# Two heads per step on 64-row stacks, with the row maxima added by a matmul of its own

## The chip, the cores and the metric

The kernel runs on the 8 cores of one Trainium2 chip. Each core takes 2 of the 16 batch entries and the cores don't talk to each other. The metric is the device time of the slowest core in microseconds (us), lower is better.

## What is computed

A gated cross-attention block and a quantised feed-forward step, cut to what matters here:

```python
xn = layernorm(x)                                  # x: 16 x 256 x 256
q = heads(xn @ Wq.T + bq); k = heads(ctx @ Wk.T + bk); v = heads(ctx @ Wv.T + bv)   # 16 heads of 16
scores = q @ k.T / 4;  scores = where(mask == 0, -1e9, scores)
attn = softmax(scores);  a = (attn @ v) @ Wo.T + bo
x = x + tanh(g_xattn) * a
x = x + tanh(g_ffn) * int8_matmul(quantise(layernorm(x)), quantise(rhs))
```

The mask of the inputs is all ones, but the kernel has to look at it: it counts the zeros and takes one of two arms.

## The kernel before

**Layout.** A head has only 16 features, and q and k are each split into a high and a low part (written by ScalarE, L385, and by VectorE, L508), so that matmuls in fp32r give the four products high*high, low*high, high*low and low*low. For this, DMAs copy the parts into stacks: `q_stack` and `k_stack` hold for each head 7 rows for each of the 16 features (4 of them used) and below them, in row 112, one more: ones in `k_stack`, minus the row maximum in `q_stack`. A score matmul thus contracts over 113 rows. GpSimd has to fill both stacks first, with 1.0 or 0.0, because 3 rows in 7 are never written: 16 memsets of 128x1024 (L284).

**One head.** Scores are computed twice. `scores_by_query` (L743) gives 128 queries x 256 keys twice, in one of three PSUM banks `s1`; VectorE reduces them to minus the row maximum (L537). After four heads (a group, 8 of them) TensorE transposes the maxima (L776), ScalarE copies them to `max_row` (L414), and a small DMA on the queue of SP brings them into row 112 of `q_stack` (L237). `scores_by_key` (L761) then gives keys x queries with the maximum already subtracted, in one of three banks `s2`; ScalarE takes the exponential to `probs` (L403). `values` (L789) multiplies four heads at once, each in its own 32 columns of the array, in two parts of 8 instructions, and ScalarE copies the result to `strips` (L419).

**Order.** Every engine follows a list written out by hand. A loop over slots n issues `scores_by_query(n)`, then `scores_by_key(n - 10)` (LAG = 10), the maxima of a group at slot 4g+5, `values` at slots 4g+17 and 4g+18, and the projections of v (L686) and the work on `rhs` in slots 1 to 7. Ahead of it stand 52 matmuls that keep the array busy, the projections of k and q (L661) of both batch entries, the transposes of the normalised x (L699) and `count_zeros` (L725). VectorE has the normalisation (L503), the low parts, `find_zeros` (L523) and `quantise_rhs` (L528 to L532) there. The queue of SP issues first all loads, then the DMAs of `k_stack` (L230) and `q_stack` (L211), between them the first three of L237; the first two of q go by GpSimd's queue. In the last slots come the transposes of strips (L802), of attn (L811) and the output projection (L831), and after the loop the rest of the second entry and the feed-forward.

**The arms.** `pe.If(has_zero != 0)` holds the slots with the mask, all unrolled, and the arm without it stands behind them as `Else`. What follows the slots stands once, behind both.

Of the kernel before, what the change touches and what calls it, by code (L numbers as in the profile page):

```python
# [20 lines left out]
SPREAD = 7  # L21
SHIFT_ROW = SPREAD * R
KROWS = SHIFT_ROW + 1
# [5 lines left out]
S1_BANKS = 3  # L29
S2_BANKS = 3  # L30
PROBS = 3 * G
VOFF = 7
STRIP_AHEAD = 0
LAG = 10
# [6 lines left out]
WARM = 52  # L41


def build(nc, x, ctx_t, mask, params, wq, wk, wv, wo, bo, rhs_t, out):
    with ExitStack() as stack:
# [11 lines left out]
        neg_ident = sb("neg_ident", [P, T, T, P], BF16)  # L57
        ones = sb("ones", [P, P])
# [40 lines left out]
        qs = each("q_stack", [P, 2, H // 2, S], F32R)  # L99
        ks = each("k_stack", [P, H // 2, 2, S], F32R)  # L100
        va = each("v_ones", [P, T, H, STRIP])
        neg_max = each("neg_max", [P, H // G, G, T])
# [24 lines left out]
        max_row = [sb(f"max_row{i}", [G * T, P], F32R) for i in range(2)]  # L127
# [6 lines left out]
        s1 = [pb(f"s1_{i}", [P, T, S]) for i in range(S1_BANKS)]  # L134
        s2 = [pb(f"s2_{i}", [P, T, S]) for i in range(S2_BANKS)]
        pv = pb("pv", [P, 2, S])
        work = pb("work", [P, 2, S])
        warm = nc.const_aps.tensor(1.0, (P, P), BF16)

        k_bank, v_bank = [s1[0], s1[2]], [s2[0], s2[1]]  # L140
        q_bank = [[s1[1][:, 0], s2[1][:, 0]], [pv[:, 0], pv[:, 1]]]
        x_bank, rhs_bank = [s2[2], work], s2[2]

        values_bank = [pv] * (GROUPS - 1) + [s2[1]]
        strip_bank = [s1[0], s1[1], s1[1], s1[1], s2[0]]
        attn_bank = {(0, 0): s1[2][:, 0], (0, 1): s1[2][:, 1], (1, 0): s1[2][:, 0], (1, 1): s2[1][:, 0]}
        o_bank = [work, s1[0]]
        y_bank = [[s2[2][:, 0], s2[2][:, 1]], [s1[1][:, 0], s2[1][:, 0]]]
        ffn_bank = [[s1[2][:, 0], s1[2][:, 1]], [pv[:, 0], s2[0][:, 0]]]

        def centred(t):

            return o_bank[t][:].rearrange("p t s -> p (t s)")[:, 0:D]
# [4 lines left out]
        def mean_column(t):  # L158
            return o_bank[t][:].rearrange("p t s -> p (t s)")[:, D:D + 1]

        names = """wk_loaded wq_loaded wv_loaded wo_loaded params_loaded rows_loaded rhs_loaded
# [3 lines left out]
            mask_flagged flag_counted flag_ready rows_filled  # L165
# [13 lines left out]
        q_high_stacked = sem("q_high_stacked")  # L179
        shift_stacked = [sem(f"shift_stacked{g}") for g in range(GROUPS)]  # L180
        k_stacked = [sem(f"k_stacked{b}") for b in range(B)]

        SLOTS = HEADS + LAG + VOFF - 2

        def max_slot(g):
            return G * g + G + 1

        def values_slot(g):
            return LAG + G * g + VOFF + 1

# [3 lines left out]
        STRIPS = {0: HEADS + 1, 1: HEADS + 1, 2: values_slot(5) + 1}  # L194
# [22 lines left out]
        def _(sp):  # L217
            def tokens(a, b):
                return a[b].rearrange("(t p) d -> p t d", p=P)

            def features(a):
                return a.rearrange("(t p) d -> p t d", p=P)


            def stack_k(b):

# [732 lines left out]
```

## Time and profile before

| what | value |
|---|---|
| median of 3 runs | 76.13 us (74.21 to 78.63) |
| the profiled execution | 74.04 us |
| its span, slowest core (3) | 72.1 us |
| spans of the 8 cores | 69.1 to 72.1 us |
| outside the span | 74.04 - 72.1 = 1.94 us |

The span runs from the first to the last instruction of the core. Busy time of TensorE is spoken of as PE (matmuls) and PEld (weight loads, which run beside matmuls). DVE is VectorE, ACT ScalarE, POOL GpSimd, SPq the queue of SP. The granted clock 1.00 is 2.4 GHz and 0.5 is 1.2 GHz.

### The profile page before, as it was taken

What the parts mean: (1) busy time and instruction counts of PE and PEld (TensorE: products, weight loads), DVE (VectorE), ACT (ScalarE), POOL (GpSimd) and SP (SyncE); (2) the same over time, 40 slices, a digit from 0 to 9 for tenths busy, and PEclk for the clock granted to TensorE, in tenths of its full rate; (3) what the DMA queues carried; (4) which work ended last, traced back from release to release, by engine and by line L of the source; (5) the groups of instructions that cost most, each with busy time, mean ns of one, the idle gap of its engine ahead of it and who ended that gap; (6) DMA issues with size and microseconds to landing.
All of it is one profiled execution on the core that took longest, in us unless ns stands there. A gap on an engine that the chain in (4) does not pass through costs nothing.

```text
span 72.1 us, 1325 instructions; the slowest of 8 cores (69.1 to 72.1 us)
## 1 busy us (share of the span) xinstructions
PE 59.6 (83%) x454; PEld 44.7 (62%) x454; DVE 49.9 (69%) x108; ACT 33.8 (47%) x77; POOL 39.7 (55%) x65
## 2 busy tenths in 40 slices
PE   5996959899067989989970999999999999998800
PEld 5995648676055788876730496755764883986300
DVE  0065999999999969998684366685250089849870
ACT  5100141574000825986870075878759745835400
POOL 5998989899979600000002699999700009342920
PEclk9999999999999999999999559999999999999996
DMA  0789998999635993345921000000000000000044
GB/s 0 215 225 280 246 329 276 244 292 252 196 93 158 302 245 94 93 125 150 115 51 61 0 5 0 2 5 2 9 2 0 0 0 0 0 0 0 0 140 151
DMA packets 7255, 7.86 MB, mean 109 GB/s; under 512 B 848, under 2 KB 6160, under 8 KB 7248
## 3 DMA queue, kind: packets, MB, share of 16 engines
q1 hardware_dynamic: 7008, 7.38, 37.8%
q0 software_dynamic: 96, 0.26, 1.3%
q10 hardware_dynamic: 144, 0.13, 0.5%
q8 instruction: 4, 0.07, 0.4%
q14 instruction: 3, 0.02, 0.1%
HBM read 3.02 MB, written 0.52 MB: 49 GB/s over the span
## 4 chain that ended last, share of the span: by engine, by line
PE 43%; DVE 29%; DMA 16%; ACT 5%; issue 2%; POOL 1%; DVEq 1%; ACTq 0%; POOLq 0%
DMA q_stack<-max_row 11%; PE pv L789 10%; PE s L761 10%; DVE xn L503 7%; PE s L743 6%; DVE rhs_amax L530 6%; DMA x_in<-in_x 5%; PE work L831 3%; PE s L802 3%; DVE q_lo L508 2%; DVE k_lo L508 2%; DVE stats L493 2%; PE s L686 2%; PE s L831 2%; DVE mask_zero L523 2%
## 5 line engine op out<-in xcount | busy, mean ns | idle before, releaser
L537 DVE TENSOR_REDUCE neg_max<-s 128x2 f32<-128x512 f32 x32 | 20.5, 685 | 5.7 <-PE s L743 5.6
L403 ACT ACTIVATE probs<-s 128x512 f32<-128x512 f32 x32 | 17.8, 597 | 2.4 <-PE s L761 2.3
L743 PE MATMUL s<-k_stack,q_stack 113*128 113x256 f32 x64 | 15.3, 330 | 3.0 <-POOL q_stack L284 2.5
L761 PE MATMUL s<-q_stack,k_stack 113*128 113x256 f32 x64 | 13.9, 308 | 2.5 <-DMA q_stack<-max_row 2.4
L743 PEld LDWEIGHTS s<-k_stack,q_stack 113*128 113x128 f32 x64 | 10.5, 202 | 6.4 <-issue 3.7
L761 PEld LDWEIGHTS s<-q_stack,k_stack 113*128 113x128 f32 x64 | 10.3, 200 | 4.2 <-DMA q_stack<-max_row 2.8
L789 PE MATMUL pv<-probs,v_ones 128*32 128x256 f32 x112 | 9.2, 408 | 0.0
L341 POOL TENSOR_SCALAR out_bias<-row,gates 128x256 f32<-128x256 f32 x1 | 0.5, 478 | 13.9 <-issue 13.9
L284 POOL MEMSET q_stack<- 128x1024 f32 x8 | 7.6, 995 | 0.1
L284 POOL MEMSET k_stack<- 128x1024 f32 x8 | 7.5, 974 | 0.1
L694 PE MATMUL s<-const-bfloat16-1.0 128*128 128x128 bf16 x64 | 6.4, 290 | 0.8 <-PEq L951 0.8
L367 POOL TENSOR_SCALAR x<-centred,mean 128x256 f32<-128x256 f32 x2 | 2.3, 1160 | 7.8 <-DVE mean L566 7.8
L694 PEld LDWEIGHTS s<-const-bfloat16-1.0 128*128 128x128 bf16 x64 | 6.1, 138 | 0.8 <-issue 0.7
L545 DVE RECIPROCAL den_inv<-s 128x16 f32<-128x16 f32 (+1 forms) x5 | 1.2, 235 | 6.4 <-PE s L802 6.4
L503 DVE TENSOR_SCALAR xn<-x_in,moments,rstd 128x256 f32<-128x256 f32 x4 | 4.8, 1233 | 0.9 <-POOL rstd L294 0.9
L419 ACT ACTIVATE strips<-pv 128x256 f32<-128x256 f32 x7 | 2.7, 385 | 5.4 <-PE pv L789 5.4
L661 PE MATMUL s<-ctx_in,wk_in 128*128 128x256 f32 x16 | 4.1, 390 | 1.0 <-DMA ctx_in<-in_ctx_t 1.0
L361 POOL TENSOR_SCALAR xc<-xb,x_mean 128x256 f32<-128x256 f32 x4 | 4.6, 1152 | 0.2
L686 PE MATMUL s<-wv_in,ctx_in 128*128 128x256 f32 x16 | 4.6, 379 | 0.0
L530 DVE TENSOR_SCALAR rhs_amax<-rhs_amax 128x2 f32<-128x2 f32 x1 | 4.3, 4328 | 0.0
L493 DVE BATCH_NORM_STATS2 stats<-x_in 128x6 f32<-128x256 f32 x4 | 1.5, 412 | 4.1 <-DMA x_in<-in_x 4.1
L294 POOL TENSOR_TENSOR rstd<-var_eps,neg_half 128x2 f32<-128x2 f32 x4 | 2.8, 705 | 2.7 <-DVE var_eps L599 2.2
(118 smaller groups left out, 95.0 us busy)
## 6 DMA issues: line engine op xcount, KB each, us to landing
k_stack<-k_hi SPq DMA_DIRECT2D x4, 256.0 KB, 4.1
k_stack<-k_lo SPq DMA_DIRECT2D x4, 256.0 KB, 4.2
q_stack<-q_lo SPq DMA_DIRECT2D x8, 128.0 KB, 2.6
q_stack<-q_hi SPq DMA_DIRECT2D x6, 128.0 KB, 2.8
x_in<-in_x SPq DMA_DIRECT2D x2, 256.0 KB, 4.6
ctx_in<-in_ctx_t SPq DMA_DIRECT2D x2, 256.0 KB, 5.9
mask_in<-in_mask SPq DMA_DIRECT2D x2, 256.0 KB, 7.2
out<-res SPq DMA_DIRECT2D x3, 128.0 KB, 1.8
```

What stands on the lines that cost most here:

```text
L284: pool.memset(rows.bitcast(F32), value).then_inc(sm["rows_filled"], 1)
L361: pool.tensor_scalar(xc[b][:, t, 0:D], xb[b][:, t], x_mean[b][:, t:t + 1], 0.0, ALU.subtract, ALU.add).then_inc(sm["xc_ready"], 1)
L403: act.activation(probs[:, i % PROBS], s2[i % S2_BANKS][:], ACT.Exp, scale=SCALE).then_inc(sm["probs_ready"], 1)
L503: dve.tensor_scalar(xn[b][:, t], x_in[b][:, t], moments[b][:, t, 0:1], rstd[b][:, t:t + 1], ALU.subtract, ALU.mult).then_inc(sm["xn_ready" ...
L530: dve.tensor_scalar(rhs_amax[:, 1], rhs_amax[:, 0], AMIN, 1.0 / QMAX, ALU.max, ALU.mult).then_inc(sm["rhs_step"], 1)
L537: dve.tensor_reduce(neg_max[b][:, h // G, h % G].unsqueeze(2), s1[i % S1_BANKS][:], AXX, ALU.max, negate=True).then_inc(sm["s1_reduced"], 1)
L661: last = pe.matmul(dst(n), left(d, n), right(d, n), start=(d == 0), stop=(d == DH - 1))
L686: last = pe.matmul(v_bank[b][:, t], ctx_in[b][:, d, t * P:(t + 1) * P], wv_in[:, d], start=(d == 0), stop=(d == DH - 1))
L694: pe.matmul(bank[:, 0, 0:P], warm, warm, start=True, stop=True)
L743: last = pe.matmul(s1[i % S1_BANKS][:, qt], qs[b][0:KROWS, h // (H // 2), h % (H // 2), qt * P:(qt + 1) * P], ks[b][0:KROWS, h % (H // 2), ...
L761: last = pe.matmul(s2[i % S2_BANKS][:, kt], ks[b][0:KROWS, h % (H // 2), h // (H // 2), kt * P:(kt + 1) * P], qs[b][0:KROWS, h // (H // 2) ...
L789: last = pe.matmul(values_bank[g][STRIP * j:STRIP * (j + 1), 0], va[b][:, kt, h + j], probs[:, (G * g + j) % PROBS, kt], start=(kt == 0), ...
```

## The change

- The stacks have 4 rows for each feature and 64 rows for each head. Heads of even number stand in rows 0 to 63, those of odd number in rows 64 to 127 (`place`), so nothing has to be filled and the 16 memsets go. k's stack of 1 MB per entry is copied in two halves, heads 0 to 7 and 8 to 15, in DMAs of 128 KB as those of q; GpSimd's queue takes 6 DMAs of the first entry. Total bytes stay.
- A slot takes two heads at once, in even slots only. Its matmuls alternate between the upper and the lower 64 rows, and between two PSUM banks. VectorE reduces both heads with one instruction over 1024 elements (`s1` has 4 banks now).
- The row maxima are no row of the stack any more. Their transpose (two full 128x128 ones instead of one of 8 columns) is copied to `max_row` as 128x256, and for each head a matmul of 64 rows x 512 columns with a selecting matrix `pick` writes them into the bank, to which the two matmuls of 256 columns add. The DMA L237 is gone.
- `scores_by_key` runs 8 heads behind. `values` is one block of 16 instructions, at slot 4g+14, and waits for the copy of the maxima of group g+2, as both use the bank `mix`.
- The norm of the second x, its transpose, its q and all of v move from ahead of the loop (or from slots 1 to 7) to slots 1 to 8; the transpose of rhs moves to slot 31, its quantisation on VectorE to slot 7.
- The loads are ordered anew (masks and wq earlier, the second x and wv last), and `param` is loaded by ScalarE's queue.
- The arm without the mask stands first, and what follows the slots stands in both arms.

```diff
-S1_BANKS = 3
+S1_BANKS = 4
-LAG = 10
+LAG = 8
+VALUES_AFTER = 14
-WARM = 52
+WARM = 60
...
-        qs = each("q_stack", [P, 2, H // 2, S], F32R)
-        ks = each("k_stack", [P, H // 2, 2, S], F32R)
-        neg_max = each("neg_max", [P, H // G, G, T])
+        qs = each("q_stack", [P, 2, H // 4, S], F32R)
+        ks = each("k_stack", [P, 2, H // 4, S], F32R)
+        neg_max = sb("neg_max", [P, GROUPS, T, P])
+        pick = sb("pick", [P, 2, P], F32R)
...
+        def place(h):
+
+            f, c = divmod(h, H // 2)
+            return f, c // 2, slice(HALF * (c % 2), HALF * (c % 2 + 1))
...
+            sp.dma_start(wq_in[:], features(wq)).then_inc(sm["wq_loaded"], 16)
+            sp.dma_start(mask_in[0][:], tokens(mask, 0)).then_inc(mask_loaded[0], 16)
+            sp.dma_start(mask_in[1][:], tokens(mask, 1)).then_inc(mask_loaded[1], 16)
+            sp.dma_start(ctx_in[1][:], features(ctx_t[1])).then_inc(ctx_loaded[1], 16)
             sp.dma_start(x_in[1][:], tokens(x, 1)).then_inc(x_loaded[1], 16)
...
+            stack_k(sp, 0, 0, k_hi, "k_hi_ready", (0, 1))
+            stack_k(sp, 0, 0, k_lo, "k_lo_ready", (2, 3))
+            stack_q(sp, 0, 0, HIGH[0:1], q_stacked[0][0])
+            stack_q(sp, 0, 0, LOW[0:1], q_stacked[0][0])
...
+            for b in range(B):
+                inverse_root(rstd[b], var_eps[b], sm["var_ready"], b + 1, sm["rstd_ready"])
+                if b == 0:
+                    stack_k(pool, 0, 1, k_hi, "k_hi_ready", (0, 1))
+                    stack_k(pool, 0, 1, k_lo, "k_lo_ready", (2, 3))
+                    stack_q(pool, 0, 0, HIGH[1:2], q_helped)
+                    stack_q(pool, 0, 0, LOW[1:2], q_helped)
...
-            def reduce_scores(i):
-                b, h = divmod(i, H)
-                dve.wait_ge(sm["s1_done"], i + 1)
-                dve.tensor_reduce(neg_max[b][:, h // G, h % G].unsqueeze(2), s1[i % S1_BANKS][:], AXX, ALU.max,
+            def reduce_scores(m):
+                g, c = divmod(m, 2)
+                dve.wait_ge(sm["s1_done"], m + 1)
+                dve.tensor_reduce(neg_max[:, g, :, c:P:HALF].rearrange("p t j -> p j t"), s1_pairs[m % 2][:], AXX, ALU.max,
...
             def scores_by_query(i, masked):
...
                 for qt in range(T):
-                    last = pe.matmul(s1[i % S1_BANKS][:, qt], qs[b][0:KROWS, h // (H // 2), h % (H // 2), qt * P:(qt + 1) * P],
-                                     ks[b][0:KROWS, h % (H // 2), h // (H // 2), :], start=True, stop=not masked)
+                    for j in range(2):
+                        f, c, rows = place(h + j)
+                        last = pe.matmul(s1[(i + j) % S1_BANKS][:, qt], qs[b][rows, f, c, qt * P:(qt + 1) * P],
+                                         ks[b][rows, f, c], start=True, stop=not masked)
...
             def scores_by_key(i, masked):
...
+                if i >= 2:
+                    pe.wait_ge(sm["probs_ready"], i + 2 - S2_BANKS)
+                shift = max_row[g % 2][:].unsqueeze(1).broadcast_to([P, T, S])
+                for j in range(2):
+                    f, c, rows = place(h + j)
+                    pe.matmul(s2[(i + j) % S2_BANKS][:], pick[rows, c % 2], shift[rows], start=True, stop=False,
+                              skip_group_check=True)
                 for kt in range(T):
-                    last = pe.matmul(s2[i % S2_BANKS][:, kt], ks[b][0:KROWS, h % (H // 2), h // (H // 2), kt * P:(kt + 1) * P],
-                                     qs[b][0:KROWS, h // (H // 2), h % (H // 2), :], start=True, stop=not masked)
+                    for j in range(2):
+                        f, c, rows = place(h + j)
+                        last = pe.matmul(s2[(i + j) % S2_BANKS][:, kt], ks[b][rows, f, c, kt * P:(kt + 1) * P],
+                                         qs[b][rows, f, c], start=False, stop=not masked, skip_group_check=True)
...
+            def values(g):
+                pe.wait_ge(sm["probs_ready"], G * g + G)
+                pe.wait_ge(sm["max_row_ready"], min(g + 3, GROUPS))
...
-            with pe.If(has_zero != 0):
+            with pe.If(has_zero == 0):
+                slots(False)
+            with pe.Else():
                 pe.wait_ge(sm["consts_ready"], 4 + T)
                 slots(True)
-            with pe.Else():
-                slots(False)
```

## Rows read from the trace of the kernel before

**Rows 1.** The page's sum by engine, and three engines' slices of 1.8 us.

```profile
PE 59.6 (83%) x454; PEld 44.7 (62%) x454; DVE 49.9 (69%) x108; ACT 33.8 (47%) x77; POOL 39.7 (55%) x65
...
PEclk9999999999999999999999559999999999999996
```

**Rows 2.** Chain that ended last, in order of time: start us, us, what.

```profile
6.29 3.04 DVE xn L503 x2
...
16.06 4.34 DVE rhs_amax L530
...
28.50 2.57 DMA q_stack<-max_row
...
34.16 5.49 DMA q_stack<-max_row
...
46.58 0.23 PE s L761 x2
46.82 0.24 PE s L743 x2
...
48.54 0.61 PE pv L789 x8
...
60.22 1.01 PE s L789 x16
```

**Rows 3.** Timeline ahead of the loop: start us, us, engine, line, [idle before <-releaser].

```profile
1.74 3.62 POOL L284 MEMSET k_stack<- 128x1024 f32 x4
...
14.56 0.86 DVE L508 SCALAR_TENSOR_TENSOR q_lo<-s,param,q_hi 128x256 fp32r<-128x256 f32 x2
...
20.46 0.71 PE L743 MATMUL s<-k_stack,q_stack 113*128 113x256 f32 x4 [2.54 <-POOL q_stack L284]
...
28.73 1.82 ACT L403 ACTIVATE probs<-s 128x512 f32<-128x512 f32 x3 [0.25 <-PE s L761]
```

**Rows 4.** Timeline of core 5: the second xn, and its first matmuls.

```profile
13.04 0.73 DVE L503 TENSOR_SCALAR xn<-x_in,moments,rstd 128x256 f32<-128x256 f32 x2
...
22.19 0.93 PEld L743 LDWEIGHTS s<-k_stack,q_stack 113*128 113x128 f32 x4 [3.93 <-issue]
```

**Rows 5.** Windows: us; busy us (instructions) of each engine; PEclk, DMA share, GB/s.

```profile
6.00:10.00 4.00, 2.75 (x17) 1.94 (x14) 3.71 (x5) 1.04 (x3) 3.94 (x5) 1.00 0.99 273
10.00:14.00 4.00, 3.47 (x18) 2.71 (x18) 3.96 (x11) 0.95 (x2) 3.30 (x5) 1.00 0.96 281
14.00:18.00 4.00, 3.92 (x20) 2.84 (x18) 3.97 (x8) 2.40 (x7) 3.99 (x6) 1.00 1.04 273
...
39.60:44.00 4.40, 4.31 (x26) 3.14 (x30) 2.40 (x5) 2.07 (x4) 3.67 (x7) 0.61 0.01 2
```

**Rows 6.** Timeline of one group in the middle of the loop, and one late exponential.

```profile
44.36 0.27 PE L776 MATMUL work<-ident,neg_max 128*8 128x128 f32 x1
...
46.02 1.57 ACT L403 ACTIVATE probs<-s 128x512 f32<-128x512 f32 x3
...
46.15 1.89 DVE L537 TENSOR_REDUCE neg_max<-s 128x2 f32<-128x512 f32 x3 [0.55 <-PE s L743]
...
47.79 0.27 PE L776 MATMUL work<-ident,neg_max 128*8 128x128 f32 x1
...
50.10 0.30 PEld L761 LDWEIGHTS s<-q_stack,k_stack 113*128 113x128 f32 x2 [0.29 <-ACT probs L403]
```

**Rows 7.** Groups by line and shape: engine, tiles, shapes, count | busy us, mean ns.

```profile
L743 PEld LDWEIGHTS s<-k_stack,q_stack 113*128 113x128 f32 x64 | 10.5, 202 | 6.4 <-issue 3.7 <-DVE neg_max L537 2.1 <-DVE k_lo L508 0.2
L419 ACT ACTIVATE strips<-pv 128x256 f32<-128x256 f32 x7 | 2.7, 385 | 5.4 <-PE pv L789 5.4
L776 PEld LDWEIGHTS work<-ident,neg_max 128*8 128x8 f32 x8 | 0.7, 83 | 2.8 <-DVE neg_max L537 2.2 <-issue 0.4
```

**Rows 8.** DMA issues: tile, queue, count, KB each, median us from issue to landing.

```profile
q_stack<-q_hi POOLq DMA_DIRECT2D x2, 128.0 KB, 4.0
```

## What it will do to the time, and why

> **What bounds the kernel now.** I read the page's sum first, then the chain that ended last, then the timeline around each long piece of it, then windows for clock and DMA. TensorE is busy for 83% of the span [rows 1], so a share says little; what ends last differs by stage.
>
> *Ahead of the loop* VectorE carries the chain. Two instructions of xn take 3.04 us, and one over 128x2 elements takes 4.34 us [rows 2]. Both lie under GpSimd's memsets: on core 5, where the memsets had ended, the second two xn took 0.73 us [rows 4]. The DMA engines are also full, 273 to 281 GB/s at shares near 1 [rows 5]. The first score matmul starts at 20.46 us, after 2.54 us without a matmul [rows 3]. The page names the last memset as its releaser. The code doesn't: the memsets that this matmul needs, those of the first entry, are over by 10.2 us. What is left is the landing of the stacks or the jump to the second arm.
>
> *In the loop* TensorE sets the pace. From one transpose of maxima to the next is 47.79 - 44.36 = 3.43 us for four heads [rows 6]. Its parts: 16 score matmuls, 0.24 us for each two (8 x 0.24 = 1.92) [rows 2], two value blocks of 0.57 to 0.61, one transpose of about 0.22. ACT needs 4 x 0.52 (three take 1.57) + 0.27 + 0.38 = 2.7 and VectorE 4 x 0.63 = 2.5 [rows 6, 7], so both wait. On core 3, the slowest, the matmuls also wait for the small DMA into row 112 (the chain has 2.57 and 5.49 us of it [rows 2]); the clock then falls to 1.2 GHz for two slices of 1.8 us [rows 1], a mean of 0.61 over 4.4 us [rows 5]. *The last stretch*, from the end of the last value block at 61.23 us to 72.1 us [rows 2], the change leaves as it is: 10.9 us.
>
> **The change part by part.**
>
> *Front.* Without memsets xn takes 0.73 us and is ready at 7.0 instead of 9.3. The low part of q's first half then comes at about 11.2 us instead of 15.0 [rows 3]: k's projection, the transposes, a copy of 0.68, 1.7 us of projection and two parts of 0.47 follow in the old order. The stall of 4.34 us goes; at slot 7 the same instruction costs about 0.2. But the first matmul needs its operands in the stacks. The nine loads ahead are 2.36 MB, k's first entry 1.0 MB, half of its q 0.5 MB: 3.9 MB. 0.94 MB have moved by 6.0 us, and at 273 GB/s [rows 5] the rest takes 10.8 us more: 16.8 us. GpSimd issues its 6 DMAs at 0.66 us each from 9.6 us, the last at 13.6, and a DMA of its queue takes 4.0 us to land [rows 8]: 17.6. I take 17.3 us, 3.2 earlier than now. Bounds: 16.1 (last issue and the 2.5 us of a DMA by SP) and 19.0.
>
> *The jump.* The wanted arm is now the one that follows. If it is the jump that ends the 2.54 us, up to 2.5 us go with it; the landing time above already stands below, so I add nothing. The jump now comes at the end, past the masked arm, when TensorE has nothing to do and VectorE and the output DMA still run for over 3 us. Nothing.
>
> *The clock.* TensorE has its last work ahead of the loop (`count_zeros`) at 12.9 us, since the work that filled 13.5 to 17.9 was moved behind the first scores. That is 4.4 us of idleness. On core 5 an idleness of 3.93 us was followed by four weight loads in 0.93 us [rows 4], where core 3 has about 0.53; so I expect 1.2 GHz for 3.6 us after the start. This takes back 1.7 us. Bounds 0 and 2.
>
> *Slots 0 to 8* now hold 5.2 us of moved projections (8 instructions of 0.215 for each v, and 8 for q) and a transpose, and their chain is serial. v of the first entry: 17.9 to 21.4 (mostly at half clock); scores, transpose of x and its copy to 23.4; q's projection to 25.2; ScalarE's parts to 26.2; VectorE's to 27.1, which the first `scores_by_key` waits for; it stands behind v of the second entry and ends at 28.6. So the first exponential starts at 28.6 us against 28.73 now [rows 3]: the whole gain of the front is eaten. The second pair then waits for v's copy, +1.0 us.
>
> *Score matmuls.* The trace shows no matmuls on 64 rows. The nearest is the values block: 8 instructions of fp32 on four 32-column parts take 0.57 to 0.61 us [rows 2] where eight full ones of 0.215 would take 1.72; parts of the array do work side by side. By this, two heads cost what one does. A query pair: 2 x 0.12 = 0.25 us instead of 0.48. A key pair: the 512-column matmuls (0.22, side by side) and 0.25, 0.45 us instead of 0.48. Upper bound, no overlap: 0.48 and 0.92. Between them lie the weight loads: a load of 8 columns takes 83 ns and one of 128 columns 202 ns [rows 7], so 120 columns cost about 0.11 us, as much as streaming 256. If loads to the two halves take turns, a pair costs 0.48 and 0.70. I take the first value, because the values row is the only one with parts side by side. *A page speaks against it:* TensorE: Matmul & The Clock Gate, Part 2 (LDWEIGHTS), of the Trainium skill says that a weight load's time goes by its columns and not by its rows. The rows on loads of 8 and 128 columns agree on the columns; if two halves then cost two loads, it is rival B.
>
> *The rest of a group.* Values in one block 1.0 us (as [rows 2], 16 in 1.01) instead of 1.14 to 1.2. The maxima: two transposes, 0.33 for 0.22, and a copy of 0.38 (as L419 [rows 7]) for 0.27. VectorE: two instructions over 1024 elements, 2 x 1.15 = 2.3 for 2.5, hidden. Changes between 64 rows, 128 rows and 32 columns: below 0.1 each, inside the above.
>
> *The pace.* Not the sum of TensorE's work (2 x 0.25 + 2 x 0.45 + 1.0 + 0.33 = 2.7) but a ring sets it. The values of a group wait for the copy of the maxima, which ScalarE does behind the second exponential of a pair; this pair's scores stand behind the values of the group before. So: values 1.0, query 0.25, key 0.45 + 0.2 until it is in PSUM, exponentials 0.57 + 0.52, copy 0.38, hand-overs 0.1: **3.47 us**, against 3.43 now. The 0.2 is from two key matmuls that take 0.5 us from wake to end [rows 6] and 0.24 in a stream.
>
> *Sum.* Key of slot 8 from 28.1. First group 2.9, start-up +1.0, five rings 17.3: slot 32 at 49.3. The last four pairs with strips, attn and output projection take TensorE 7.2 us before (52.0 to 59.2) and about as much after (less 1.2 for a values block that shrinks, more 0.9 for rhs and strips that come later): 56.4. Then the sixth values block, the second half of the projection and the last values, 2.9: 59.3 instead of 61.23. Gain 1.9 us, of which 4 us are the small DMA and its clock on core 3, less 2 us of what the moved work costs. Span 72.1 - 1.9 = 70.2, with 1.94 outside: **72.1 us** against the 74.04 of the profiled execution. The median before, 76.13, stands 2.8% above that; I put the forecast at 72.3.
>
> **Rivals.**
>
> A, the clock stays. No loss of 1.7 us after the start, or the stacks land by 16: 70.4, down to 69. For it: on core 3 the clock held through 2.54 us. Against: the idleness is longer.
>
> B, weight loads take turns. Ring: values 1.0, query 0.48, key 0.70 + 0.2, 1.47, hand-overs: 3.95. Five of them +2.4, the rest +1.6: 76.1, in or above the 2% band. For it: the columns that set a load's time.
>
> C, no overlap at all, the other side of my forecast. The 512-column matmul is then work that wasn't there: 32 x 0.22 = 7 us. Ring 4.15 to 4.5, sum 78.5 to 80. It decides from a key pair of about 0.7 us upwards. For it: matmuls in fp32r of this trace all use the whole height. Against: the values.
>
> D, the loop gives more than the ring says: if ScalarE gets its copy ahead, the pace is its own work, 4 x 0.52 + 2 x 0.38 = 2.85: 5 x 0.6 = 3 us less, 69. Against it stands the order of ScalarE's list.
>
> **How the numbers follow.** Forecast 0.42 (70.6 to 73.8), A 0.12, D 0.10, B 0.21, C 0.15. About 2% is what a measurement of this kernel can tell: faster means below 72.6. From the forecast 0.30, all of A and D: 0.52. Within 2%: 0.12 of the forecast, 0.09 of B: 0.21. Slower: 0.12 of B and C: 0.27. The range leaves out the lowest part of A and D and C's upper half: 68.6 to 77.5.
>
> **What would show it.** Right: first L743 at 17.3 us, clock 0.5 after it, first exponential near 28.6, four score matmuls of a pair in 0.25 us, 3.4 to 3.5 us for a group, ScalarE's copy of the maxima releasing the values. Wrong: a pair in 0.48 us or more; loads of the two halves one behind the other; a first matmul past 19 us; a first exponential below 27.

## The result, and the profile after

| what | before | after |
|---|---|---|
| median of 10 runs each | 75.23 us (74.21 to 78.63) | 76.2 us (75.59 to 80.65) |
| the profiled execution, its span | 74.04 us, 72.1 (core 3) | 76.22 us, 74.4 (core 7) |
| spans of the 8 cores | 69.1 to 72.1 us | 71.1 to 74.4 us |

The changed kernel takes 1.018 times as long as the one before (95% interval 1.012 to 1.024), where 72.3 us had been forecast. Ratios leave out executions in which one die's clock was disturbed, medians don't; below, where too few undisturbed ones were left for a ratio, the medians of the kernel and of before on the same chip stand beside each other.

First the page of the kernel after: the sum by engine, then slices of 1.9 us of TensorE's busy tenths and its granted clock.

```profile
PE 61.4 (83%) x502; PEld 44.1 (59%) x502; DVE 41.6 (56%) x92; ACT 34.7 (47%) x77; POOL 29.4 (39%) x56
...
PE   5999995603999999789999999999799997997400
...
PEclk9999999995556999999999999999999999999965
```

Against [rows 1], VectorE lost 8.3 us and GpSimd 10.3 us of work, and TensorE *gained* 1.8. The clock falls behind the idle slices at 15 to 18 us, where core 3 of the kernel before kept it.

The chain that ended last (core 7), in order of time: start us, us, what. The start, then one group of four heads, then the last slots.

```profile
13.06 4.71 DMA q_stack<-q_lo
...
30.07 0.60 ACT probs L373
...
41.90 1.07 PE mix L777 x16
42.97 0.43 PE s L720 x4
43.41 0.24 PE s L743 x2
43.64 0.24 PE s L748 x4
43.88 0.37 PE mix L764 x2
44.25 0.43 PE s L720 x4
44.68 0.39 PE s L743 x2
45.07 0.23 PE s L748 x4
45.30 0.08 issue
45.38 1.07 PE mix L777 x16
...
49.92 0.59 PE s L674 x4
50.51 0.45 PE s L696 x4
50.95 0.43 PE s L743 x2
...
52.16 0.68 ACT rhs_q L442
52.84 0.37 ACT rhs_scale L444
...
60.25 0.42 DVE centred L537
```

A group takes 45.38 - 41.90 = 3.48 us, as forecast (3.47). The chain books nearly all of it to TensorE, because it counts each stage up to its modelled end. By that count: queries 0.44 + 0.43, shifts 0.23 + 0.39, keys 0.24 + 0.31 (with 0.08 of "issue"), maxima 0.37, values 1.07. The scores of two heads do cost what one head's did: two shift matmuls of 512 columns 0.24, four key matmuls of 256 columns 0.24. So the two halves of the array work side by side, and Rival C is out.

What releases the values is seen better from the starts in a timeline (core 2, one group):

```profile
40.45 1.07 PE L777 MATMUL mix<-probs,v_ones 128*32 128x256 f32 x16
...
42.46 1.09 ACT L373 ACTIVATE probs<-s 128x512 f32<-128x512 f32 x2 [0.50 <-PE s L748]
...
43.43 0.39 ACT L385 ACTIVATE max_row<-mix 128x256 fp32r<-128x256 f32 x1
...
43.92 1.07 PE L777 MATMUL mix<-probs,v_ones 128*32 128x256 f32 x16
```

It is the forecast's ring, closed without a gap: values 1.00, queries 0.34, shifts and keys until the exponentials start 0.67, exponentials until the copy of the maxima starts 0.97, the copy (L385) 0.39, hand-over 0.10, together 3.47 us.

Last, a typical core. On core 2 TensorE waits 0.2 us at most for the small DMA of the kernel before. The last row of its timeline is, before (span 69.8)

```profile
67.67 0.37 ACTq L485 DMA_DIRECT2D out<-res  x1
```

and after (span 73.0)

```profile
69.60 0.35 ACTq L457 DMA_DIRECT2D out<-res  x1
```

Its path in four parts, by the starts of such rows in both timelines:

| core 2 | before | after | change |
|---|---|---|---|
| until the first exponential | 29.98 | 28.61 | -1.4 |
| from there to the start of the last values block | 27.88 | 30.44 | +2.6 |
| from there to the issue of the last output DMA | 9.81 | 10.55 | +0.7 |
| from there to the end of the span | 2.13 | 3.40 | +1.3 |

All cores after take 41.0 us from the first exponential to the last output DMA. Before, seven cores took 37.3 to 38.9, and core 3, from which the prediction had its rows, 41.2.

### The profile page after: what moved, and what is told of

It is laid out like the page before. It is cut to its first block, busy times and chain, and to the rows that moved or that the text cites. A ratio compares the mean times of both kernels' runs of the same rounds, so it can differ in the third digit from the quotient of the medians.

```text
span 74.4 us, 1392 instructions; the slowest of 8 cores (71.1 to 74.4 us)
## 1 busy us (share of the span) xinstructions
PE 61.4 (83%) x502; PEld 44.1 (59%) x502; DVE 41.6 (56%) x92; ACT 34.7 (47%) x77; POOL 29.4 (39%) x56
## 3 DMA queue, kind: packets, MB, share of 16 engines
q1 hardware_dynamic: 7312, 6.82, 29.3%
## 4 chain that ended last, share of the span: by engine, by line
PE 66%; DVE 9%; DMA 6%; ACT 6%; POOL 4%; issue 3%; DVEq 1%; ACTq 0%
PE mix L777 10%; PE s L720 8%; PE s L669 8%; PE s L662 8%; PE s L743 7%; DMA q_stack<-q_lo 6%; PE s L748 5%; PE s L636 5%; PE s L820 4%; POOL k_stack L225 3%; PE mix L764 3%; ACT probs L373 2%; DVE amax L545 2%; DVE neg_max L509 2%; PE s L832 2%
## 5 line engine op out<-in xcount | busy, mean ns | idle before, releaser
L509 DVE TENSOR_REDUCE neg_max<-s 128x4 f32<-128x1024 f32 x16 | 19.4, 1222 | 8.8 <-PE s L720 8.6
L720 PE MATMUL s<-k_stack,q_stack 64*128 64x256 f32 x64 | 8.6, 350 | 3.7 <-DMA q_stack<-q_lo 3.7
L720 PEld LDWEIGHTS s<-k_stack,q_stack 64*128 64x128 f32 x64 | 5.2, 200 | 8.1 <-issue 7.5
L777 PE MATMUL mix<-probs,v_ones 128*32 128x256 f32 x112 | 7.5, 383 | 0.9 <-ACT probs L373 0.5
L743 PE MATMUL s<-max_row,pick 64*128 64x512 f32 x32 | 7.5, 463 | 0.7 <-ACT v_ones L378 0.4
L748 PEld LDWEIGHTS s<-q_stack,k_stack 64*128 64x128 f32 x64 | 6.1, 185 | 0.7
L748 PE MATMUL s<-q_stack,k_stack 64*128 64x256 f32 x64 | 6.4, 276 | 0.0
L777 PEld LDWEIGHTS mix<-probs,v_ones 128*32 128x32 f32 x112 | 3.4, 108 | 3.0 <-issue 1.3
L662 PEld LDWEIGHTS s<-wv_in,ctx_in 128*128 128x128 f32 x16 | 4.0, 260 | 1.1 <-issue 0.2
L820 PE MATMUL s<-wo_centred,attn_t 128*128 128x257 f32 x16 | 4.1, 387 | 0.0
```

What stands on the lines that cost most here:

```text
L509: dve.tensor_reduce(neg_max[:, g, :, c:P:HALF].rearrange("p t j -> p j t"), s1_pairs[m % 2][:], AXX, ALU.max, negate=True).then_inc(sm["s1 ...
L662: last = pe.matmul(v_bank[b][:, t], ctx_in[b][:, d, t * P:(t + 1) * P], wv_in[:, d], start=(d == 0), stop=(d == DH - 1))
L720: last = pe.matmul(s1[(i + j) % S1_BANKS][:, qt], qs[b][rows, f, c, qt * P:(qt + 1) * P], ks[b][rows, f, c], start=True, stop=not masked)
L743: pe.matmul(s2[(i + j) % S2_BANKS][:], pick[rows, c % 2], shift[rows], start=True, stop=False, skip_group_check=True)
L748: last = pe.matmul(s2[(i + j) % S2_BANKS][:, kt], ks[b][rows, f, c, kt * P:(kt + 1) * P], qs[b][rows, f, c], start=False, stop=not masked, ...
L777: last = pe.matmul(values_bank[g][STRIP * j:STRIP * (j + 1), 0], va[b][:, kt, h + j], probs[:, (G * g + j) % PROBS, kt], start=(kt == 0), ...
```

## Experiments on the loop

**Without the 512-column matmuls.** The kernel after, with the two matmuls of `pick` taken out of `scores_by_key` (so the exponential is of scores without their maxima).

```diff
-                    pe.matmul(s2[(i + j) % S2_BANKS][:], pick[rows, c % 2], shift[rows], start=True, stop=False,
-                              skip_group_check=True)
...
-                                         qs[b][rows, f, c], start=False, stop=not masked, skip_group_check=True)
+                                         qs[b][rows, f, c], start=True, stop=not masked, skip_group_check=True)
```

> The changed kernel without the 512-column matmuls: the second scores aren't shifted by the maxima, everything else (maxima, their transposes and copies, all waits) is kept. It leaves out the subtraction of the row maximum. Theory: TensorE sets the pace of the loop with 3.3 of its 3.47 us, of which the added matmuls have 0.57; without them ScalarE's 2.95 us become the bound: pace 2.95 to 3.1, 2.5 to 3.5 us off the time. Rival: the ring over the copy of the maxima sets it; then it falls by one pair's 0.25 us only, some 1.5 us.

Measured: 75.25 us median of 9 runs, before 76.44. The timeline of core 2, TensorE, from one values block to the next:

```profile
40.56 1.07 PE L776 MATMUL mix<-probs,v_ones 128*32 128x256 f32 x16 [0.31 <-ACT probs L373]
41.56 0.50 PE L720 MATMUL s<-k_stack,q_stack 64*128 64x256 f32 x4
41.90 0.40 PE L747 MATMUL s<-q_stack,k_stack 64*128 64x256 f32 x4
42.23 0.44 PE L763 MATMUL mix<-ident,neg_max 128*128 128x128 f32 x2
42.60 0.50 PE L720 MATMUL s<-k_stack,q_stack 64*128 64x256 f32 x4
42.99 0.50 PE L747 MATMUL s<-q_stack,k_stack 64*128 64x256 f32 x4
43.81 1.07 PE L776 MATMUL mix<-probs,v_ones 128*32 128x256 f32 x16 [0.31 <-ACT probs L373]
```

By the starts of the stages a group is 1.00 (values), 0.34 and 0.39 (queries), 0.33 and about 0.43 (keys; the second four end 0.10 us later behind their start) and 0.37 (maxima), 2.86 us of TensorE; the rest to 3.25 is a wait for ScalarE. The pace falls by 0.22, one pair's shifts, and no further, as the rival of the expectation had it: the ring over the copy of the maxima sets the pace, 3.47 us with a pair's shifts in it and 3.25 without. From the first exponential to the last output DMA five cores take 39.0 us instead of 41.0, the other three 40.2.

**The copy of the maxima ahead of the exponentials of its slot**, on ScalarE.

```diff
+                for g in range(GROUPS):
+                    if n == max_slot(g) + 1:
+                        evacuate_max(g)
                 if 0 <= n - LAG < HEADS:
                     exp_head(n - LAG)
```

> The changed kernel with ScalarE's copy of the maxima ahead of the second exponential of its pair. Ring theory (of the prediction): the values wait for this copy, so the pace of a group falls from 3.47 us by up to 0.5, some 2.5 us in all. Rival, TensorE's own work: its matmuls leave only gaps of 0.1 us in a group, the copy came just in time; then a group falls by less than 0.15 us and the time by less than 0.8.

Measured: 75.9 us, ratio to before 1.018 (1.004 to 1.032). Core 2, again one values block and the next, with the weight loads (PEld) of both shift stages:

```profile
39.91 1.07 PE L778 MATMUL mix<-probs,v_ones 128*32 128x256 f32 x16
...
41.14 0.19 PEld L744 LDWEIGHTS s<-max_row,pick 64*128 64x128 f32 x2
41.26 0.40 PE L744 MATMUL s<-max_row,pick 64*128 64x512 f32 x2
...
41.49 0.39 PE L749 MATMUL s<-q_stack,k_stack 64*128 64x256 f32 x4
...
41.93 0.60 ACT L373 ACTIVATE probs<-s 128x512 f32<-128x512 f32 x1 [0.49 <-PE s L749]
42.18 0.50 PE L721 MATMUL s<-k_stack,q_stack 64*128 64x256 f32 x4
...
42.58 0.19 PEld L744 LDWEIGHTS s<-max_row,pick 64*128 64x128 f32 x2
42.58 0.50 PE L744 MATMUL s<-max_row,pick 64*128 64x512 f32 x2
...
43.24 1.07 PE L778 MATMUL mix<-probs,v_ones 128*32 128x256 f32 x16
```

The values no longer wait for the copy, and a group takes 3.33 us, of which the two shift stages have 0.23 + 0.34 = 0.57. The ring held 0.14 us of each group, and the first exponential to the last output DMA shrank from 41.0 to 39.8 us. The prediction's sum of TensorE's work was 2.7, and its Rival D hoped for 0.6 us from this order.

Not all of the 3.33 is work. The second pair's shifts wait for the exponential that frees their PSUM bank (`probs_ready` in `scores_by_key`, three banks): it ends at 42.53, and they start 0.05 us later, together with their own weight loads, which in the first pair start 0.12 us ahead of the matmuls. By the two shift stages and the two query stages (0.34 and 0.40) this wait holds some 0.17 us of the group, an estimate; no run took it away.

**The two heads one after the other.** In `scores_by_query` the loop over the heads goes outside that over the halves of the queries.

```diff
-                for qt in range(T):
-                    for j in range(2):
+                for j in range(2):
+                    for qt in range(T):
```

> The changed kernel with the four score matmuls of a query pair issued half by half (two on the upper 64 rows, then two on the lower) instead of alternating. If matmuls and weight loads of the two halves run side by side when they alternate, as the forecast had it, the four take 0.43 us or more instead of 0.23 to 0.3 and a group grows by 0.2 to 0.4 us from 3.47. Rival, nothing overlaps in query pairs (they show 0.43 us in the chain already): the pace stays at 3.47.

Measured: 76.54 us (76.23 and 76.85), ratio 1.017 (0.9995 to 1.035); pace 3.47, a query stage still 0.34 to 0.39. The order of the two halves within a stage makes no difference. By its expectation the run can't tell whether the matmuls of a query stage overlap; that those of the two halves do is shown by the key stage, four in 0.24 us.

Part of what a query stage has above its 0.25 us goes with the change of shape ahead of it: behind a values block of 32-column parts it takes 0.34 (from its start to the next stage's), where the first shifts, behind queries of their own shape and rows, take 0.23 for as many columns. Behind a transpose of 128 rows it takes 0.39, and the last 0.05 of this is the wait for the exponential. The Trainium skill, TensorEngine Tiling (Array Packing), Key Properties, says that a change of the tiling mode drains TensorE; the rows agree, at about 0.1 us for each of these two. No run took a change of shape away by itself.

## Experiments on the front

**The arms exchanged:** the masked one first again, everything else as after.

```diff
-            with pe.If(has_zero == 0):
-                slots(False)
-            with pe.Else():
+            with pe.If(has_zero != 0):
                 pe.wait_ge(sm["consts_ready"], 4 + T)
                 slots(True)
+            with pe.Else():
+                slots(False)
```

> The changed kernel with only the two arms swapped (mask arm first, as before). Theory: in the changed kernel TensorE jumps past the mask arm at its end, and this jump ends the span: from the last DMA issue to the end 3.3 us instead of 2.1. With the arms swapped the jump falls into the wait for the stacks (3.7 us of idleness) and is hidden. Expected: end 1.2 us shorter, first score matmul within 0.5 us of 18.0, time down by 0.8 to 1.3 us. Rival 1: the landing of the output DMAs takes the longer, not the jump: no change at the end. Rival 2: the jump isn't hidden by the stacks' wait: first score matmul 1 us or more later, time the same.

Measured: 79.68 us (78.04 to 80.67), before 76.42. The page's clock row:

```profile
PEclk9999999999555557999999999999999999999999
```

The first scores start at 20.3 to 21.9 us instead of 17.0 to 18.0, and five slices are at half clock. The first scores of core 0:

```profile
20.33 0.79 PE L720 MATMUL s<-k_stack,q_stack 64*128 64x256 f32 x4 [5.54 <-issue]
```

ScalarE has the flag ready at 15.07 us there, so the jump holds TensorE for 5.3 us (5.3 to 6.1 over the cores), and nothing else releases it. In the kernel after, without the jump, the landing of q's low part released the same matmuls 2.9 to 3.5 us after the flag. The tail in turn has 2.1 to 2.4 us from the last output DMA to the end. The jump ahead of the slots isn't hidden in this kernel, since its stacks land earlier.

**The kernel before with the arm order of the kernel after** (unmasked first, the tail in both arms).

```diff
-            with pe.If(has_zero != 0):
+            with pe.If(has_zero == 0):
+                slots(False)
+                finish()
+            with pe.Else():
                 pe.wait_ge(sm["consts_ready"], 4 + T)
                 slots(True)
-            with pe.Else():
-                slots(False)
...
+                finish()
```

> The kernel before with only the arms changed: the one without the mask first, and what follows the slots in both. Theory: what ended the wait ahead of the first score matmul was the jump (from the flag at 15.4 us to 20.5 us), not the landing of the stacks; without it the first scores start at 18 to 19.5 us, and the end grows by the 1.2 us that the jump costs there (3.3 us from the last DMA issue instead of 2.1). Expected: between 0.3 faster and 1.2 slower, since the start is still held up by VectorE's instruction of 4.3 us. Rival (the prediction's): the stacks' landing ended it; first scores within 0.5 us of 20.4 to 22.2, and only the end's 1.2 us are added.

Measured: 75.86 us (74.55 to 77.42), before 76.44. First scores at 20.0 to 21.7, before 20.3 to 22.2; the end grows from 2.1 to between 2.7 and 3.1. Without the jump the first scores come 0.3 to 0.5 us earlier only (in the kernel before 4.9 to 6.2 us after the flag): the landing of the stacks ends nearly as late, so the jump was nearly hidden there.

**The gap filled at once:** 44 constant matmuls behind `count_zeros`.

```diff
+            keep_warm(44, s2[0])
```

> The changed kernel with 44 small bf16 matmuls on constants behind the count of zeros, so that TensorE isn't idle while the stacks land (14.1 to 18.0 us on core 7). Theory: on seven of eight cores the clock fell to 1.2 GHz after the first scores because of this idleness; core 6, whose clock held, had its first exponential 2.6 us earlier (27.5 against 30.1). Expected: granted clock full from 14 us on, first exponential at 27.5 on all cores, 2.0 to 2.6 us off the time of the changed kernel. Rival: the start is bound by the moved projections and their waits whatever the clock, and core 6 was early for another reason; then below 0.7 us.

Measured: 76.58 us, ratio 1.021 (1.004 to 1.038). On six cores the clock held behind the fillers, and from the first score to the first exponential it is 9.8 us there, as on core 6 of the kernel after, whose other cores take 11.3 to 12.2. But the first scores came at 18.3 to 20.1 instead of 17.0 to 18.0, and it came out even. Why they were late stays open: on core 0 the fillers end at 17.25, and the DMA of q's low part releases the first scores at 18.82, though it was issued at 13.80, in the kernel after at 13.87.

**v of the first entry ahead of the arms,** with 20 fillers.

```diff
-                    if n in V_PARTS:
+                    if n in V_PARTS and n > 1:
...
             count_zeros()
+            project_v(*V_PARTS[1])
+            keep_warm(20, s2[0])
```

> The changed kernel with the projection of the first entry's v (8 instructions) and 20 small constant matmuls in the gap behind the count of zeros instead of in slot 1. Theory: the moved work costs twice, once by its place in the serial chain of slots 0 to 8 and once because the gap that it left lets the clock fall. Keeping the clock alone shortened the way from the first score matmul to the first exponential from 11.0 to 12.1 us down to 9.8. With v out of slot 1 this way should be 8.0 to 8.5 us, with the clock held on most cores, and the time 2 to 3 us below that of the changed kernel. Rival: the first scores come as much later as the chain gets shorter (they came at 18.3 to 20.1 us with 44 fillers instead of 17.0 to 18.4); then below 1 us.

Measured: 76.18 us, ratio 1.0125 (1.006 to 1.019). Cores 2 and 7 kept their clock, with 8.5 us from the first score to the first exponential and a span of 70.3 us on core 7; six lost it, core 6 with a span of 74.1. The slowest core counts, so a gain on some cores is none.

**All moved projections back,** but v of the second entry.

```diff
-        X_SLOT, Q_SLOT = 3, 5
+        X_SLOT, Q_SLOT = 3, 3
...
-                if n == Q_SLOT + 2:
+                if n == Q_SLOT + 4:
...
-                    if n == X_SLOT:
-                        transpose_x(1)
-                    if n == Q_SLOT:
-                        project_q(1)
...
             count_zeros()
+            project_v(*V_PARTS[1])
+            transpose_x(1)
+            project_q(1)
```

> v of the first entry, the transpose of the second x and its q are projected right behind count_zeros, ahead of the arms, as in the kernel before; only v of the second entry stays in slot 7. Theory: TensorE is the serial bound from its first score to its last, so work moved into the idle stretch ahead of the first scores (3.7 us on core 0) comes off the path: 2.0 for v, 0.66 and about 0.9 for transpose and its copy, 2.0 for q, 5.5 us in all, of which 3.7 fit into the gap; the first scores come at about 19.5 instead of 17 to 18, the five stages of scores then go at VectorE's 1.25 us each, the first exponential starts at 27 instead of 28.9, and the clock falls on fewer cores. Time 74.5 to 75. Rival: the projections of the second entry wait for xn of x (ready at 16.6) and delay the first scores by all that they save behind them: the first exponential stays at 28.9 and the time at 76.2.

Measured: 75.72 us (75.31 to 76.39), before 75.61. First scores at 19.5 to 20.4, first exponential at 26.7 and 27.1 where the clock held, and at 28.0 to 29.7 on the six cores where it fell. The mechanism is as expected, the time not, because of the clock: it now falls behind the stretches in which TensorE waits for VectorE between the first scores.

## Experiments on the end

**Only one arm:** the branch and the masked arm left out.

```diff
-            with pe.If(has_zero == 0):
-                slots(False)
-            with pe.Else():
-                pe.wait_ge(sm["consts_ready"], 4 + T)
-                slots(True)
+            slots(False)
```

> The masked arm and the branch of TensorE are left out (the flag is still read; with the mask of all ones the result is the same), so no jump is left anywhere. Theory: the jump past the masked arm after the last work of TensorE costs the kernel its end, 3.3 us from the last output DMA to the end of the span instead of 2.1 with the arm that jumps in front. So the gap falls back to 2.1 to 2.2 on all cores and the time by 1.1 us, to about 75.1. The start of the first scores (17 to 18 us) then stays, since the stacks set it. Rival: the longer end comes from the output DMA itself or from its neighbours, then the gap stays at 3.3 and the time at 76.2. Third: the branch instruction in front also costs; then the first scores come up to 1 us earlier.

Measured: 75.19 us (74.87 to 75.33), before 75.61 on this chip; the kernel after had 76.2. On core 0 (span 73.0) the last row is this; from it to the end 2.1 to 2.3 us are left on every core, where the kernel after has 3.2 to 3.4 on six cores and 2.7 on two.

```profile
70.91 0.35 ACTq L457 DMA_DIRECT2D out<-res  x1
```

The first scores start at 16.9 to 18.0 as after, so the branch costs nothing in front when it isn't taken. With the jump past the masked arm the span ends 4.1 to 4.9 us after TensorE's last matmul, without it 3.5 to 3.7: VectorE and the output DMA cover 3.6 us of it, and what sticks out is 1.1 to 1.2 us on six cores and 0.5 on two. The Trainium skill, Runtime: NRT & Kernel Launch, Instruction fetch mechanics, says that a taken branch to a target outside the fetched window waits for a fetch. The runs agree that the taken jump waits, and give the price here; that it is the fetch, no run shows.

**The second half of the output projection a slot earlier.**

```diff
-        OUT_SLOT = {(0, 0): HEADS + 5, (0, 1): HEADS + 6}
+        OUT_SLOT = {(0, 0): HEADS + 5, (0, 1): HEADS + 5}
```

> The changed kernel with the second half of the first output projection in slot 37 instead of 38, ahead of the last scores and of a values block (1.07 us). Theory: VectorE's centring of the first entry waits for this projection and the rest of the tail hangs on VectorE's order (its normalisation of the last strips stands behind the quantisation). Expected: centring starts 1.2 to 1.6 us earlier and the end comes 0.6 to 1.3 us earlier. Rival: TensorE's last values block sets the tail; then what the projection gains the scores lose, and the time stays within 0.3.

Measured: 76.33 us (76.06 to 76.61), before 76.42. `centred` (L537) comes 1.8 to 1.9 us earlier after the first exponential, the values block before the last 0.9 us later, the last one at the same time (on core 2 within 0.05 us), and from the first exponential to the last output DMA it is 40.3 instead of 41.0 us.

## The mends together

**Projections back, copy first, output projection earlier:** the edits of three experiments above in one kernel.

```diff
-        OUT_SLOT = {(0, 0): HEADS + 5, (0, 1): HEADS + 6}
-        X_SLOT, Q_SLOT = 3, 5
+        OUT_SLOT = {(0, 0): HEADS + 5, (0, 1): HEADS + 5}
+        X_SLOT, Q_SLOT = 3, 3
...
+            project_v(*V_PARTS[1])
+            transpose_x(1)
+            project_q(1)
...
+                    if n == max_slot(g) + 1:
+                        evacuate_max(g)
                 if 0 <= n - LAG < HEADS:
                     exp_head(n - LAG)
```

> The kernel with moved projections ahead of the arms, plus the copy of the maxima ahead of ScalarE's exponentials of its slot, plus the output projection's second half a slot earlier. If the three gains lie on the same serial path of TensorE they add: 1.2 us (copy first), 0.65 (output projection) and 1.5 to 2 (projections) off the 76.2 of the changed kernel: 73 to 73.5 by the profiled spans, below the kernel before. Rival: each alone moved the measured time by less than 0.4 us, since the clock and the landing of the stacks make the slowest core; then 75.5 to 76.

Measured: 73.36 us (72.29 to 73.69) beside 75.61 of before on the same chip. From the first exponential to the last output DMA all cores take 39.1 us: 41.0 less 1.2 less 0.7, they add. The clock still fell on six cores. Windows of core 6 (us; busy us of each engine; PEclk, DMA share, GB/s):

```profile
16.00:18.00 2.00, 1.00 (x6) 0.42 (x4) 1.03 (x3) 0.79 (x2) 0.48 (x2) 1.00 0.87 296
18.00:20.00 2.00, 1.54 (x7) 1.38 (x8) 0.00 (x0) 0.41 (x1) 0.00 (x0) 1.00 0.94 314
20.00:22.00 2.00, 1.12 (x11) 0.59 (x9) 0.99 (x1) 0.84 (x2) 0.00 (x0) 1.00 0.64 221
22.00:24.00 2.00, 1.08 (x6) 0.59 (x6) 2.00 (x4) 0.00 (x0) 0.00 (x0) 0.79 0.56 197
24.00:26.00 2.00, 2.00 (x8) 1.56 (x8) 2.00 (x3) 0.38 (x1) 0.00 (x0) 0.50 0.55 194
```

TensorE isn't idle for long anywhere, at most 1.2 us at once, but busy for 4.7 of the 8 us from 16 to 24. Then the clock is at 1.2 GHz just as 3.8 us of projections begin.

**The same with 51 constant matmuls where TensorE waits.**

```diff
+            keep_warm(12, s2[0])
             transpose_x(1)
+            keep_warm(11, s2[0])
             project_q(1)
...
+                    if n == 4:
+                        keep_warm(18, mix)
...
+                            if g == 0:
+                                keep_warm(10, mix)
                             transpose_max(g)
```

> The kernel with all three mends, and constant matmuls in the stretches in which TensorE waits between its last projections and the first exponential: 12 ahead of the transposes of the second x, 11 ahead of its q, 18 ahead of the scores of slot 4, 10 ahead of the first transpose of maxima (0.05 us each at full clock). None of them delays the landing of a stack. Theory: the clock falls because TensorE is idle in these stretches; with the fillers it holds on most cores, the first exponential starts at 27 on all of them (it started at 27.0 and 27.3 on the two cores where the clock held, 27.6 to 30.2 on the six where it fell), and the slowest core, 28.7 to 30.2 until now, gains 1.2 to 2 us: 71.8 to 72.5 against 73.36. Rival: the fall goes by something else than these stretches (a core keeps or loses its clock whatever fills them); then the clock falls on six or seven cores as before, and the time stays at 73.4 or rises by what the fillers push back, 0.3 us.

Measured: **71.43 us** (71.28 to 71.71), ratio to before **0.950** (0.940 to 0.961). The page's clock row, and the windows of core 7 in the same stretch:

```profile
PEclk9999999999999999999999999999999999999975
```

```profile
16.00:18.00 2.00, 1.93 (x20) 1.58 (x20) 1.47 (x4) 0.60 (x1) 0.60 (x2) 1.00 0.69 240
...
20.00:22.00 2.00, 2.00 (x21) 1.48 (x20) 0.52 (x1) 0.84 (x2) 0.00 (x0) 1.00 0.85 297
22.00:24.00 2.00, 1.99 (x28) 1.57 (x26) 2.00 (x3) 0.00 (x0) 0.00 (x0) 1.00 0.58 202
```

The clock holds on all eight cores until the last slice. The first exponential starts at 26.1 to 26.8 on six cores and at 27.6 and 27.8 on two whose first scores started a microsecond later; spans are 67.8 to 69.6 us. The fillers' own time is not seen: from the first scores to the first exponential it is 6.77 us on every core, as on the two cores of the run above whose clock held.

This kernel beats both. That the 64-row stacks are what pays is not shown: no run gave the fillers or the other orders to the kernel before, whose clock fell too. Against core 2 of that kernel the gain lies in the front, where the memsets are gone: the first exponential starts at 26.5 instead of 30.0 us. From there to the last output DMA it is 39.1 us, still more than the 37.7 of before, and the end is 3.4 instead of 2.1.

## Why the prediction was wrong, step by step

In short: the 4 us credited for the small DMA were worth about 1.4, and four terms of the sum were too small, the start of the first exponential (by 1.5 us), the last slots (0.6), the last stretch with its centring (0.7), and the jump at the end, put at nothing (1.2).

- **The path it was counted on.** The stall of the small DMA, 2.57 and 5.49 us in the chain of core 3 [rows 2], was credited with 4 us. It is gone as forecast, but no core but core 3 lost that much by it. There TensorE waited 2.18 us for the second of these DMAs, on cores 1 and 7 (spans 71.6 and 71.4) 1.05 and 1.39, elsewhere 0.2 or less. The way from the first exponential to the last output DMA was 41.2 us on core 3, 38.8 on cores 1 and 7 and 37.3 to 37.7 on the rest, of which core 5 had the longest span, 70.7 us. Without the stall the slowest core would thus have gained some 1.4 us, not 4 (an estimate). Against 70.7 the forecast's own span of 70.2 is hardly a gain, and the terms below add 4.2 us to it; on core 2 the change costs 3.2 us.
- **"TensorE's work 2.7, a ring sets it".** The ring was right, in its mechanism and in its 3.47 us: the values do wait for the copy of the maxima, and a run with that copy first is 0.14 us a group faster. Two of its terms were off and cancel by luck: queries 0.34 for 0.25, exponentials 0.97 for 1.09. What was mis-sized is TensorE's own work beside it, which leaves so little to be had by breaking the ring: 3.33 us (with the 0.17 of waiting) for 2.7. Its terms: queries 0.34 and 0.40 for 0.25 each; a key pair with its shifts 0.56 and 0.66 for 0.45; maxima 0.36 for 0.33; values 1.0 was right. Sharing the array brings the score matmuls of a group from 1.92 [rows 2] to 1.39 us, and the shifts, 0.57, take it all.
- **Rivals B and C.** Loads of the two halves run side by side: a key stage of four takes 0.24. The values block was the right row to go by. Rival B's time, 76.1, is what was measured, but not by its ring of 3.95.
- **First scores at 17.3 us:** measured 17.0 to 18.0. The landing set it, the DMA of q's low part on GpSimd's queue (issued by 13.06, 4.71 us under way; forecast 13.6 and 4.0 [rows 8]).
- **The clock, 1.7 us:** seven of eight cores lost it behind 3.3 to 3.8 us without a matmul, core 6 kept it behind 3.14. The length of the gap alone doesn't decide it: in the run with the copy first core 7 lost the clock behind 2.97 us (granted 0.50, 1.2 GHz, from 18 to 22 us). The first exponential started at 27.47 on core 6 and 28.5 to 30.1 on the others: 1.0 to 2.6 us, of which the forecast had 1.7. On core 7, windows by time (columns as above):

```profile
14.00:18.00 4.00, 0.27 (x3) 0.10 (x3) 1.52 (x4) 0.97 (x4) 1.79 (x4) 0.85 0.92 305
18.00:22.00 4.00, 3.98 (x12) 3.04 (x12) 1.23 (x1) 0.00 (x0) 0.00 (x0) 0.50 0.58 193
22.00:26.00 4.00, 3.89 (x22) 2.67 (x21) 2.45 (x2) 1.58 (x3) 0.00 (x0) 0.79 0.34 117
```

- **First exponential at 28.6:** 28.5 to 29.3 on six cores, 30.07 on the slowest. "The whole gain of the front is eaten" was right for core 3 of before (28.73); against its own 29.98 core 2 kept 1.4 us.
- **The last slots.** Key of slot 32 to the end of the last values was forecast at 10.0 us; on core 7 it is 61.58 - 50.95 = 10.6. (The terms written down give 56.2 for the stage that it puts at 56.4.) The transposes of rhs and its scales, moved there, are in the chain with 1.04 us of TensorE, and their two copies with 1.05 us of ScalarE.
- **"The last stretch is left as it is", 10.9 us:** 74.4 - 61.58 = 12.8. The output projection's second half stands behind a values block now, so that on core 2 `centred` leads the last values by 0.3 us instead of 1.5, which goes with 0.7 us at the end (the kernel with that projection a slot earlier got 0.7 back). The rest is the jump.
- **The jump at the end, "Nothing":** 1.1 to 1.2 us on six cores, by the kernel with one arm. This was costed at nothing by a cover (VectorE and the output DMA run for over 3 us). The cover is as long as it said, 3.6 us, but the jump ends 4.1 to 4.9 us after TensorE's last matmul.

The sum for core 7: 70.2 + 1.5 (first exponential) + 0.2 (from there to the key of slot 32, 20.9 for 20.7) + 0.6 (last slots) + 1.2 (jump) + 0.7 (centring) = 74.4, as measured.

## What to carry to other kernels

Count a stall that one core shows at its longest as worth no more than the distance to the slowest core that hardly has it, and make the sum on such a core as well. Where a matmul is made cheaper by packing, add up what the packing brings with it (an extra matmul, changes of shape); here the two were equal. When work is moved off the front of a kernel that TensorE bounds, look at what fills the hole. A jump is hidden only if the work beside it is longer than the jump, so size both. Putting the work back, filling the waits with constant matmuls and mending two orders turned a loss of 1.8% into a gain of 5%.

## What the runs showed of the hardware that was not expected

- A taken jump past an unrolled arm holds TensorE for several microseconds: ahead of the slots the first scores came 5.3 to 6.1 us after the flag, and at the end the span closed 4.1 to 4.9 us after the last matmul. What it costs is what sticks out of the other work: 3 us of later first scores in front, 1.1 to 1.2 us behind (3.2 to 3.4 against 2.1 us behind the last output DMA on six cores).
- The granted clock fell in stretches without any long idleness (busy 4.7 of 8 us, waits of at most 1.2 us), and 51 constant matmuls of about 0.07 us each in the holes kept it at 2.4 GHz on all eight cores. With them the kernel went from 73.36 to 71.43 us. Their own time was not seen (6.77 us from the first scores to the first exponential with and without them), as TensorE waited there anyway.
- Weight loads into the upper and the lower 64 rows of the array overlap as their matmuls do: in the chain of the kernel after a key stage has four loads and four matmuls in 0.24 us, where [rows 7] have 0.20 for one load.
